# Reordering TensorE's and ScalarE's work on the last image ahead of the last gate search

## The diff under test

TensorE's list and ScalarE's list are reordered; no function is changed. On TensorE the last block of image 7's sums (S, 7, 3, 4) goes from ahead of total 3 of pair 2 to behind image 6's pixel stage; total 4 goes into that stage, behind its part 3; the variance of image 7 (V, 7) goes ahead of its mean (M, 7), and the mean from behind total 4 to behind total 7; total 10 goes into image 7's pixel stage, behind its part 4. `keep_clock` makes 185 matmuls in all instead of 198. On ScalarE the last two squares of image 7 (Q, 7, 2, 4) are done in one task ahead of the pixel copy K, 6 and of the row sums R, 7, 1, and V, 7 goes ahead of U, 7.

```diff
-                 (S, 7, 3, 4), (T, 2, 3), (W, 2), (X, 6, 0, 1), (W, 1), (X, 6, 1, 2), (W, 1),
-                 (X, 6, 2, 3), (W, 1), (X, 6, 3, 4), (W, 1), (X, 6, 4, 5), (W, 1),
-                 (X, 6, 5, 6), (W, 1), (X, 6, 6, 7), (W, 1), (T, 2, 4), (W, 4), (M, 7),
-                 (W, 3), (T, 2, 5), (W, 6), (T, 2, 6), (W, 6), (T, 2, 7), (V, 7), (W, 3),
-                 (T, 2, 8), (W, 2), (X, 7, 0, 1), (W, 1), (X, 7, 1, 2), (W, 1), (X, 7, 2, 3),
-                 (W, 1), (T, 2, 9), (X, 7, 3, 4), (W, 1), (X, 7, 4, 5), (W, 1), (X, 7, 5, 6),
-                 (W, 1), (X, 7, 6, 7), (W, 2), (T, 2, 10), (L1, 3, 0, 7), (SP, 2, 0, 3),
...
+                 (T, 2, 3), (W, 2), (X, 6, 0, 1), (W, 1), (X, 6, 1, 2), (W, 1), (X, 6, 2, 3),
+                 (W, 1), (X, 6, 3, 4), (W, 1), (T, 2, 4), (X, 6, 4, 5), (W, 1), (X, 6, 5, 6),
+                 (W, 1), (X, 6, 6, 7), (S, 7, 3, 4), (T, 2, 5), (W, 4), (T, 2, 6), (W, 2),
+                 (V, 7), (W, 2), (T, 2, 7), (M, 7), (W, 3), (T, 2, 8), (W, 2), (X, 7, 0, 1),
+                 (W, 1), (X, 7, 1, 2), (W, 1), (W, 1), (T, 2, 9), (X, 7, 2, 3), (W, 1),
+                 (X, 7, 3, 4), (W, 1), (X, 7, 4, 5), (W, 1), (T, 2, 10), (X, 7, 5, 6), (W, 1),
+                 (X, 7, 6, 7), (L1, 3, 0, 7), (SP, 2, 0, 3), (H, 3), (SP, 2, 3, 4),
...
-                 (V, 6), (G, 1, 7), (D, 2, 1), (R, 7, 0), (G, 1, 10), (U0, 7), (Q, 7, 0, 2),
-                 (G, 1, 15), (R, 7, 1), (K, 6), (Q, 7, 2, 3), (U, 7), (Q, 7, 3, 4), (V, 7),
-                 (K, 7), (A, 3), (G, 2, 2), (E, 3), (G, 2, 5), (G, 2, 7), (Z, 3), (G, 2, 10),
...
+                 (V, 6), (G, 1, 7), (D, 2, 1), (G, 1, 10), (R, 7, 0), (U0, 7), (Q, 7, 0, 2),
+                 (G, 1, 15), (Q, 7, 2, 4), (K, 6), (R, 7, 1), (V, 7), (U, 7), (K, 7), (A, 3),
```

More of the change, by code:

```diff
@@ L538, in _ @@
                  (W, 1), (SP, 1, 13, 15), (W, 2), (T, 2, 2), (S, 7, 2, 3), (SP, 1, 15, 16),
-                 (S, 7, 3, 4), (T, 2, 3), (W, 2), (X, 6, 0, 1), (W, 1), (X, 6, 1, 2), (W, 1),
-                 (X, 6, 2, 3), (W, 1), (X, 6, 3, 4), (W, 1), (X, 6, 4, 5), (W, 1),
-                 (X, 6, 5, 6), (W, 1), (X, 6, 6, 7), (W, 1), (T, 2, 4), (W, 4), (M, 7),
-                 (W, 3), (T, 2, 5), (W, 6), (T, 2, 6), (W, 6), (T, 2, 7), (V, 7), (W, 3),
-                 (T, 2, 8), (W, 2), (X, 7, 0, 1), (W, 1), (X, 7, 1, 2), (W, 1), (X, 7, 2, 3),
-                 (W, 1), (T, 2, 9), (X, 7, 3, 4), (W, 1), (X, 7, 4, 5), (W, 1), (X, 7, 5, 6),
-                 (W, 1), (X, 7, 6, 7), (W, 2), (T, 2, 10), (L1, 3, 0, 7), (SP, 2, 0, 3),
[L546 to L550, removed]
+                 (T, 2, 3), (W, 2), (X, 6, 0, 1), (W, 1), (X, 6, 1, 2), (W, 1), (X, 6, 2, 3),
[5 more added lines that the diff above has]
+                 (X, 7, 6, 7), (L1, 3, 0, 7), (SP, 2, 0, 3), (H, 3), (SP, 2, 3, 4),
+                 (L2, 3, 0, 1), (SP, 2, 4, 6), (L2, 3, 1, 2), (SP, 2, 6, 7), (L2, 3, 2, 3),
+                 (SP, 2, 7, 9), (L2, 3, 3, 4), (SP, 2, 9, 12), (T, 3, 0), (SP, 2, 12, 15),
+                 (T, 3, 1), (SP, 2, 15, 16), (T, 3, 2), (T, 3, 3), (T, 3, 4), (T, 3, 5),
+                 (T, 3, 6), (T, 3, 7), (T, 3, 8), (T, 3, 9), (T, 3, 10), (SP, 3, 0, 16)])
         @block.scalar
@@ L678, in _ @@
                  (G, 1, 2), (U, 6), (E, 2), (Q, 6, 3, 4), (G, 1, 6), (Z, 2), (D, 2, 0),
-                 (V, 6), (G, 1, 7), (D, 2, 1), (R, 7, 0), (G, 1, 10), (U0, 7), (Q, 7, 0, 2),
-                 (G, 1, 15), (R, 7, 1), (K, 6), (Q, 7, 2, 3), (U, 7), (Q, 7, 3, 4), (V, 7),
-                 (K, 7), (A, 3), (G, 2, 2), (E, 3), (G, 2, 5), (G, 2, 7), (Z, 3), (G, 2, 10),
-                 (G, 2, 11), (D, 3, 0), (G, 2, 12), (G, 2, 13), (G, 2, 14), (G, 2, 15),
-                 (D, 3, 1), (G, 3, 2), (G, 3, 5), (G, 3, 7), (G, 3, 10), (G, 3, 13),
-                 (G, 3, 15)])
+                 (V, 6), (G, 1, 7), (D, 2, 1), (G, 1, 10), (R, 7, 0), (U0, 7), (Q, 7, 0, 2),
+                 (G, 1, 15), (Q, 7, 2, 4), (K, 6), (R, 7, 1), (V, 7), (U, 7), (K, 7), (A, 3),
+                 (G, 2, 2), (E, 3), (G, 2, 5), (G, 2, 7), (Z, 3), (G, 2, 10), (G, 2, 11),
+                 (D, 3, 0), (G, 2, 12), (G, 2, 13), (G, 2, 14), (G, 2, 15), (D, 3, 1),
+                 (G, 3, 2), (G, 3, 5), (G, 3, 7), (G, 3, 10), (G, 3, 13), (G, 3, 15)])
         @block.gpsimd
```

## The program it belongs to

```python
def _L0_conv_ref(x, W1, W2):            # x here is _gn(x), the group norm of the input
    b, c, h, w = x.shape
    y = jnp.mean(x, axis=1).reshape(b, h * w)                  # 3136 pixels
    y = jax.nn.relu(jnp.einsum('bi,oi->bo', y, W1))            # 196 hidden units
    y = jax.nn.sigmoid(jnp.einsum('bh,oh->bo', y, W2))
    idx = jnp.argsort(jnp.abs(y), axis=1)[:, :REMOVED_NUM]     # the lower half of the gates
    y = y.at[rows, idx].set(0.0)
    return jnp.broadcast_to(y.reshape(b, 1, SPATIAL, SPATIAL), (b, PLANES, SPATIAL, SPATIAL))

def _gn(v, G=32, eps=1e-5):             # per image and group of 8 channels
    ...
    return ((g - m) / jnp.sqrt(s + eps)).reshape(v.shape)

x = x + _L0_conv_ref(_gn(x), L0_conv_W1, L0_conv_W2)           # x: (64, 256, 56, 56) float32
```

## The kernel as it stood

| | us |
|---|---|
| median of 3 runs | 188.26 |
| lowest and highest | 187.41 and 190.88 |
| the profiled execution's own time | 188.34 |
| its span on the slowest core (core 2) | 186.6 |
| spans of the eight cores | 183.2 to 186.6 |
| PE busy on core 2 | 138.9 |
| DVE busy | 108.1 |
| ACT busy | 73.9 |
| POOL busy | 59.4 |
| mean granted TensorE clock, core 2 | 0.890 of full speed |

### One profiled run, no edit

How to read it: one execution, slowest core, us unless ns; L and a number is a source line. 1 busy time by engine, 2 the same in 40 slices (tenths; PEclk the granted TensorE clock), 3 DMA queues, 4 the chain that set the end, 5 groups by cost and what they waited for, 6 DMA issues and landing times.

```text
span 186.6 us, 3429 instructions; the slowest of 8 cores (183.2 to 186.6 us)
## 1 busy us (share of the span) xinstructions
PE 138.9 (74%) x1318; PEld 64.1 (34%) x1318; DVE 108.1 (58%) x280; ACT 73.9 (40%) x173; POOL 59.4 (32%) x60
## 2 busy tenths in 40 slices
PE   0079999998999999999989996799999611067100
PEld 0023454553333625645527531345463100011000
DVE  0079197003668499703655888474689777989100
ACT  2001112013769387768757554377002630023100
POOL 6000010102100363004102058451206979549900
PEclk9999999999999999999999999699999955555555
DMA  6999999999999999998999999999943686659996
GB/s 187 255 304 328 353 350 308 329 329 338 330 322 334 318 336 321 367 390 240 242 285 406 330 243 267 333 396 358 349 179 129 279 362 264 254 192 358 357 347 213
DMA packets 13704, 56.80 MB, mean 304 GB/s; under 512 B 1124, under 2 KB 2660, under 8 KB 13556
## 3 DMA queue, kind: packets, MB, share of 16 engines
q1 hardware_dynamic: 13400, 56.30, 89.8%
q10 hardware_dynamic: 288, 0.29, 0.6%
HBM read 30.90 MB, written 25.69 MB: 303 GB/s over the span
## 4 chain that ended last, share of the span: by engine, by line
PE 38%; DMA 29%; DVE 13%; POOL 5%; ACT 4%; issue 4%; POOLq 1%; SPq 1%; ACTq 0%
DMA out<-xs 18%; PE net_bank L494 15%; PE sums_ps L338 6%; DMA xs<-x 6%; DMA count_consts<-count_table 5%; DVE xs L766 5%; POOL xs L726 4%; DVE marks L803 4%; PE net_bank L446 3%; PE stat_bank L387 3%; PE net_bank L414 3%; PE spread_ps L480 3%; ACT marks L597 2%; PE count_bank L454 1%; DVE count_consts L813 1%
## 5 line engine op out<-in xcount | busy, mean ns | idle before, releaser
L494 PE MATMUL net_bank<-count_consts 128*128 128x512 f16 x192 | 56.2, 395 | 11.3 <-DMA count_consts<-count_table 10.7
L726 POOL TENSOR_TENSOR xs<-xs,gate_copy 128x784 f32<-128x784 f32 x22 | 40.4, 1854 | 31.9 <-ACT gate_copy L658 31.9
L766 DVE TENSOR_TENSOR xs<-xs,spread_ps 128x784 f32<-128x784 f32 x42 | 38.4, 966 | 6.8 <-PE spread_ps L480 6.6
L597 ACT ACTIVATE marks<-xs,small 128x1568 uint8<-128x1568 f32 x24 | 38.4, 1602 | 0.5
L803 DVE TENSOR_SCALAR_CACHE_REDUCE marks<-gates,count_consts 128x392 uint8<-128x392 f32 x40 | 24.8, 621 | 20.0 <-ACT gates L639 18.7
L338 PE MATMUL sums_ps<-xs,consts 128*32 128x392 f32 x256 | 26.8, 513 | 3.4 <-DMA xs<-x 3.4
L494 PEld LDWEIGHTS net_bank<-count_consts 128*128 128x128 f16 x192 | 19.7, 116 | 27.9 <-DMA count_consts<-count_table 10.7
L480 PE MATMUL spread_ps<-masks,count_consts 128*128 128x392 bf16 x64 | 21.0, 394 | 6.4 <-DVE xs L766 3.5
L777 DVE BATCH_NORM_STATS2 masks<-xs 128x6 f32<-128x392 f32 x32 | 15.2, 553 | 10.6 <-DMA count_consts<-count_table 10.6
L658 ACT COPY gate_copy<-spread_ps 128x392 f32<-128x392 f32 x22 | 10.4, 486 | 26.6 <-PE spread_ps L480 24.4
L808 DVE SCALAR_TENSOR_TENSOR count_consts<-count_bank,count_consts 128x16 int32<-128x16 f32 x40 | 7.0, 175 | 21.6 <-PE count_bank L454 21.6
(11 more groups left out here) (61 smaller groups left out, 108.4 us busy)
## 6 DMA issues: line engine op xcount, KB each, us to landing
xs<-x SPq DMA_DIRECT2D x32, 784.0 KB, 23.6
out<-xs SPq DMA_DIRECT2D x20, 784.0 KB, 12.8
out<-xs SPq DMA_DIRECT2D x4, 1568.0 KB, 10.1
w_sb<-w SPq DMA_DIRECT2D x1, 2352.0 KB, 27.5
out<-xs SPq DMA_DIRECT2D x5, 392.0 KB, 3.9
w_sb<-w SPq DMA_DIRECT2D x2, 784.0 KB, 29.0
out<-xs SPq DMA_DIRECT2D x1, 1176.0 KB, 4.7
w_sb<-w_rest SPq DMA_DIRECT2D x2, 392.0 KB, 29.0
```

What stands on the lines that cost most here:

```text
L494: t.matmul(bank[:, :], before, before.unsqueeze(1).to_broadcast([P, 4, P]), start=True, stop=True)
L597: sc.activation(unread, xs[:, n % SLOTS, t2, h * CUT:(h + 1) * CUT], ACT.Square, bias=minus_shift[n % 2], accum_out=squares[n % 2][:, j:j ...
L726: nc.gpsimd.tensor_tensor(values, values, gate, ALU.add).then_inc(pool_added, 1)
L766: v.tensor_tensor(values, values, gate, ALU.add).then_inc(added, 1)
```

## On the chip

Run time went down by 1.1%.

| | before | after |
|---|---|---|
| median of 20 runs, us | 189.05 | 186.68 |
| lowest and highest | 187.41, 190.88 | 185.70, 189.19 |
| ratio, 95% interval | | 0.9887 [0.9859, 0.9915] |
| spans of the eight cores | 183.2 to 186.6 | 181.7 to 187.4 |
| clock-keeping matmuls written | 198 | 185 |

A forecast was written before the change was run, and what follows sets the result against it. The prediction took TensorE's fixed order of work to bound the stretch up to pair 3's first layer; starting that layer at 135.4 us against 137.05 gave minus 1.6 us of 188.3, so 186.7 us, range 184.9 to 188.6.

The forecast's parts named there:

- The chain runs almost wholly over TensorE: From image 7's first-half landing, near 117.7 us, to pair 3's first layer, waits run over TensorE; VectorE waits 1.24 us.
- priced at 0.22 us each: TensorE's clock-keeping matmuls: 13 dropped, of about 0.22 us each, from 1.31 us for six.
- one gain of the moved sums, the moved round and the 13 matmuls: Pair 2's search: moved sums (0.80 us), earlier fourth round and dropped matmuls gain some 1.2 us at round 4, about 2 at its end.
- The squares and the variance: Image 7: squares end near 128 instead of 130.6 us; variance waits only for mean and GpSimd, no longer for round 7.
- the pixel stage of image 7: Image 7's pixel stage starts at 132.1 us against 133.74.
- The first layer and the mask: Pair 3's first layer starts at 135.4 us against 137.05; pair 2's mask moves by about as much.
- The sum: Whole kernel: minus 1.6 us of 188.3, giving 186.7 us; search, adds and stores of pair 3 shift together.
- The clock as the way to the other side: Rival: TensorE's clock falls, layers of 2.59 and 3.2 us double, about 192 us; chance 0.06 for slower by over 2%.

## Review

### Why the prediction was right, and where it was not

**The outcome.** Forecast were 186.7 us, 0.8% less than the 188.26 known then; measured were 186.68 us against 189.05, 1.13% less [0.85, 1.41]. That the two figures meet to 0.02 us is luck: the forecast took 1.6 us off the median of three runs, 188.26, and 20 runs put that median at 189.05. The main cause is TensorE's own time: 13 matmuls that nobody reads stood in a stretch where the gate search and image 7's statistics waited for TensorE. Left out alone, in the old order, they brought the time to 0.9932 of before; the new order with all 198 such matmuls took 1.0017 of before. The rest, about 0.45%, is most likely the wait for image 7's last landing, which the new order puts behind other work: with that wait alone taken away (the block summed other, landed data) the kernel before took 0.9955. The two products fit, 0.9932 times 0.9955 is 0.9887, but the last step is not proven: fewer matmuls and no landing wait together, in the old order, measured 0.991, with an interval of 0.987 to 0.995. The spans of the median core in the timed runs speak for it: 0.91 us shorter with fewer matmuls alone, 0.81 without the landing wait alone, 2.01 with both.

**"The chain runs almost wholly over TensorE."** Right up to round 5 of the search. VectorE waited 1.24 us for round 4's total, and with fewer matmuls alone 0.77; the next round shrank from 1.90 us to VectorE's own 1.33. The rounds behind it keep VectorE's pace either way, 1.32 to 1.33 us with six matmuls between them and with four, so the four left out there bring nothing. The matmuls were priced at 0.22 us each from six that took 1.31. The Trainium skill, page "TensorE: Matmul & The Clock Gate", section "Wait — 56ns, not 53.3ns?", gives 215.7 ns from start to start for 512 columns at full clock; the trace agrees with its 0.218.

**The credit between order and matmuls.** This is what the reasoning lacked, though it left the sum whole: the prediction made one gain of the moved sums, the moved round and the 13 matmuls, some 1.2 us at round 4 of the search and about 2 at its end, and gave none of them its share. Measured were 1.75 us at round 4 and 2.12 at the total of the ties, so the first of the two was too small. The shares are not alike. The new order alone starts the first layer 0.73 us later than before. It fills the stretch from round 4 to round 5 with the end of a pixel stage and a block of sums, and VectorE then waits 1.90 us for round 5. Only with the matmuls gone is there room. The 13 matmuls took 2.8 us of TensorE (0.218 us each); leaving them out brings the first layer 0.94 us in the old order and 1.92 in the new one.

**The squares and the variance.** The squares were to end 2.6 us earlier and did so by 2.88; the pixel stage of image 7 was to start 1.64 us earlier and did by 1.57. The prediction has the variance wait for the mean and for GpSimd; in the changed order it stands ahead of the mean, and it is the pixel stage that waits for the mean and GpSimd's coefficients, with 0.34 us of waiting on TensorE. With the pause between the squares put back the variance holds up TensorE for 1.05 us and the kernel takes 0.9961 of before. The squares without a pause belong to the new order, and the old one with fewer matmuls doesn't need them: there the variance comes behind round 7 in any case.

**The first layer and the mask.** Forecast were 1.65 us for the layer, and for the mask "about as much". Measured were 1.19 and 1.95. The stage from pixels to first layer was taken as unchanged at 3.3 us, and takes 3.62: the total of the ties now stands inside it and waits some 0.1 us for VectorE, two parts of the stage come behind it, and the copy of the pixels is no longer hidden. The search gained 2.12 us at its end, 0.8 of which lies idle, since TensorE is in the first layer when the mask is ready.

**The sum.** Minus 1.6 us was forecast and minus 2.1 measured (1.6 to 2.7). The trace's medians have only 1.26 us, at the gates of pair 3. What the prediction left out is that a core can wait for the last landing of image 7. Five of eight cores of before waited 0.3 to 1.4 us for it; after, none. With the sums put back ahead of round 3, the median core of the one profile lost nothing (16.49 against 16.43 us to the first layer), while the slowest waited 1.86 us and ran more than 8 us at 1.2 GHz; that kernel took 0.9952 of before, and 0.9905 when the same block took data that had landed. In the timed runs of these two the median core was 0.90 and 1.81 us shorter than before's, so there the wait is paid by most cores. Where the missing 0.9 us between trace and time comes from stays open. It is not that the change helps the slowest core most: over the timed runs the slowest stands 1.6 us above the median core in the changed kernel, and 1.5 to 1.7 us in before. One profile of each kernel may be too few, as the landings differ from core to core, but no run here shows that.

**The clock as the way to the other side.** The prediction's rival was that with fewer matmuls the clock would fall in the two layers, for about 192 us. It did not: it reads 1.00 on every core from 124 to 146 us, and the layers stand in that stretch. It did fall in kernels in which TensorE stood still at the last block of sums: 1.67, 1.86 and 2.26 us of waiting for the landing were each followed by a clock of about 0.5, and 1.40 us by none. The Trainium skill tells in "TensorE: Matmul & The Clock Gate", section "Loop structure matters more than you think", that long waits for DMA between matmuls let the array go cold; these three waits agree with it.

### What to carry to other kernels

Work that only keeps the clock up has a price wherever another engine waits for TensorE: compare the pace of the rounds with that engine's own (1.33 us here), and fill only up to it. Where one in-order queue serves a search and also waits for transfers, place the item that needs the last landing behind the work that doesn't, and look at all cores, in more runs than the profiled one: in a single profile the wait at one block was anything from 0 to 2.3 us. When an order and a thinning come in one change, run each alone: here leaving out the matmuls gave 0.68% by itself, and the order nothing without it.

### What the runs showed of the hardware that was not expected

Waits of about 2 us ahead of dense work were followed by a long low clock in several cores. At image 7's last block of sums TensorE stood still for 1.67, 1.86 and 2.26 us on three cores, and 7 to 10 us at 1.2 GHz followed (granted clock 0.50 to 0.63 in the stages from 124 to 132 us), though TensorE was busy all through them; a core that waited 1.40 us kept 2.4 GHz. The length of the wait doesn't settle it alone: at the block two earlier, in the kernel before without the landing wait, a core that waited 2.03 us fell to 0.71 in the next stage and one that waited 1.88 us kept 1.00. With the squares late, one core that waited only 1.05 us at the variance of image 7, in a stage of 2 us in which TensorE was busy for 0.84, read 0.57 in the mean of the 4 us that followed. In the worst case the first layer stood 21.2 us behind round 1's total instead of 16.5; 1.4 of these 4.7 us had come by round 3's total (5.91 us against 4.49), the rest came with the low clock.

The thinner stretch of the changed kernel did not do that: with 3.69 to 3.74 us of each 4 busy between 122 and 134 us, core 5 kept 1.00.
